# A post-norm transformer kernel on one core: the residual's shift, routing's constants and the order of the mixed steps

## Chip, core and metric

One core of a Trainium2 chip runs the whole program. The metric is the device time of one execution in microseconds. Three runs of the kernel before took 1273.75, 1274.88 and 1276.64 us; the median is 1274.88.

## What is computed

4096 tokens of width 128 go through four layers, each with a residual and a norm:

```python
x = _layernorm(x + _L0_attn_ref(x, ...))   # attention over the 16 heads of one token
x = _layernorm(x + _L0_ffn_ref(x, ...))    # feed-forward, silu(gate) * up, hidden 384
x = _layernorm(x + _L1_attn_ref(x, ...))   # eight blocks, below
x = _layernorm(x + _L1_ffn_ref(x, ...))    # 64 experts, top 8, plus a shared one

for i in range(8):                         # a block of _L1_attn_ref
    residual = x
    Q = elu(x @ Wq[i] + bq[i]) + 1
    K = elu(x @ Wk[i] + bk[i]) + 1
    value = x @ Wv[i] + bv[i]
    KV = einsum('nsh,nsh->nh', K, value); Ksum = sum(K, axis=1)
    V = Q * KV[:, None, :] / (Q * Ksum[:, None, :] + 1e-6)
    x = _ln(gelu(V @ Wo[i] + bo[i]) + residual, ln1_s[i], ln1_b[i])
    residual = x
    x = _ln(gelu(gelu(x @ W1[i] + b1[i]) @ W2[i] + b2[i]) + residual, ln2_s[i], ln2_b[i])
```

## The kernel before

The tokens are eight chunks of 512, one for each sequence, and a chunk is four tiles of 128. Activations that matmuls read lie transposed (width on the partitions) in `xt`; the norms are computed token-major. The first attention is a stage of its own (to about 183 us). Then `stage_bcd` runs the feed-forward, the blocks and the routing as one software pipeline over steps `s` from -4 to 75. Each engine has its own program with the same loop over `s`; the order inside one step of an engine is the order of the `if`s in its source, and semaphores bind the engines.

`chunk(s, lag)` is the feed-forward chunk that is `lag` steps into its work: lag 0 the hidden products (`gate_up`, `ffn_hidden`), 1 the down product and the residual sum (L757, L1192), 2 the norm, 3 the return into `xt`, 4 a copy. So chunk 7 starts at s = 3 and the feed-forward norm (`B`) ends at s = 5. `item(s, lag)` is the block item n = s - lag, that is block n // 8 and chunk n % 8, for 64 items: lag 0 the q, k, v products (L728, L730, L732) with their exponentials and products, A_WO = 1 the Wo product (L696), A_N1 = 2 the first norm (`L1`), A_W1 = 3 the W1 products (L685), A_W2 = 4 the W2 products (L805), A_N2 = 5 the second norm (`L2`), A_RET = 6 its return into `xt`. `mixed` steps (s = 0 to 4) have both kinds of work. From s = 64 on the routing's steps run beside the last block items.

The parts of a norm are helpers: `norm_fwd` (transposes on TensorE, L429), `norm_stats` (VectorE, L436 sums and L441), `norm_rstd` (GpSimd, L447 and the power L449), `norm_apply` (VectorE, L456), `norm_back` (transposes, L465). L1 reads its residual sum from SBUF (`c_third`) and writes `c_third`; L2 reads PSUM and writes `kept`, the residual in `base`. A trace row of L456 names its output: c_third is the first norm of a block, base the second.

GpSimd's step, in the order of its source: L1's rstd, the shift of the residual (L1397, `kept += ln2_b`), the multiply of q and z (L1413), rstd of B, the sum with the W2 product (L1435), L2's rstd, the sum with the Wo product (L1447), the scale of the residual (L1453, `kept *= ln2_s`).

Other lines used below: L1152, L1154, L1173, L1178, L1180 (VectorE: q and k features), L1249 (VectorE: k*v with its sum, which frees the v bank for the next L732), L1126 (VectorE: bias of Wo), L1231 (VectorE: first norm's scale and shift into `xt`), L936 and L1011 (ScalarE: gelu of Wo and of W2), L1119 (VectorE: feed-forward hidden product).

`d_constants` (15 instructions on VectorE, L1094 to L1111) makes tables that only the routing and the experts read; it runs at the start of step 8. GpSimd's eight copies into `fold` (L1389) wait for it at step 9. SyncE loads a block's weights when the last shift of two blocks ago is counted in `res_done`.

Of the kernel before, what the change touches and what calls it, by code (L numbers as in the profile page):

```python
# [9 lines left out]
ALU = mybir.AluOpType  # L10
# [466 lines left out]
def stage_bcd(nc, k, a):  # L477
# [10 lines left out]
    with ExitStack() as ctx:  # L488
# [602 lines left out]
        def _(dve):  # L1091
            def d_constants():
                dve.wait_ge(made_done, 4)
# [7 lines left out]
                dve.wait_ge(const_done, 7)  # L1101
                dve.tensor_scalar(scale[:], two_i[:].bitcast(F32), pplus[:], None, ALU.mult).then_inc(const_done, 1)
                dve.tensor_reduce(same_e[:], k.ident[:].rearrange("p (a e) -> p e a", e=HALF), AX.X, ALU.add).then_inc(const_done, 1)
                dve.tensor_reduce(fold_r[:].rearrange("p (q a) -> p q a", q=2), k.ident[:].rearrange("p (a m q) -> p q a m", m=HALF // 2, q=2), AX.X, ALU.add)\
# [25 lines left out]
            for s in range(-HEAD, FROM + ROUTE):  # L1130
                r = s - FROM
                shape = [P, TPC * NG, 8, HALF]
                if s == NC:
                    d_constants()
                mixed = chunk(s, 1) is not None
# [10 lines left out]
                if i := item(s, 0):  # L1146
                    n, g, c = i
                    if c == 0:
                        weights(dve, g)
                        dve.tensor_scalar(b1p[:, g % 2, :], k.wqkv[:, g % 2, 3 * D:3 * D + 2], 1.0, None, ALU.add).then_inc(b1p_done, 1)  # L1150
                    dve.wait_ge(eq_done, n + 1)
                    dve.tensor_scalar(eq[:], eq[:], 1.0, -1.0, ALU.min, ALU.add).then_inc(eqstep_done, 1)  # L1152
                    dve.wait_ge(eqstep_done, 2 * n + 1)
                    dve.tensor_scalar(eq[:], eq[:], 1.0, None, ALU.add).then_inc(eqstep_done, 1)  # L1154
                if (c := of(r, 0, NC)) is not None:
                    dve.wait_ge(fwd_done, c + 1)
# [10 lines left out]
                if (i := item(s, A_N1)) and not mixed:  # L1167
                    n, g, c = i
                    norm_apply(dve, k, L1, n, c)
                if i := item(s, 0):  # L1170
                    n, g, c = i
# [3 lines left out]
                    if c == 0:  # L1175
# [5 lines left out]
                                             accum_out=ksum[:, c:c + 1]).then_inc(kf_done, 1)  # L1181
                if (c := chunk(s, 2)) is not None:
                    norm_stats(dve, k, B, c, c)
                if (c := chunk(s, 0)) is not None:
                    ffn_hidden(c, 0)
                if (c := chunk(s, 2)) is not None:
                    norm_apply(dve, k, B, c, c)
                if (c := chunk(s, 1)) is not None:
                    dve.wait_ge(down_done, c + 1)
                    if c >= 2:  # L1190
                        dve.wait_ge(B.fwd_done, c - 1)
                    dve.tensor_tensor(B.y[:, c % 2, :], b_g[:], k.xt[:, at(c)], ALU.add).then_inc(B.y_ready, 1)  # L1192
                if (i := item(s, A_N1)) and mixed:
                    n, g, c = i
                    norm_stats(dve, k, L1, n, c)
                if (c := chunk(s, 0)) is not None:
                    ffn_hidden(c, 1)
                    out_bias(s)
                    ffn_hidden(c, 2)
                if (i := item(s, A_N1)) and mixed:  # L1200
                    n, g, c = i
                    norm_apply(dve, k, L1, n, c)
                if (c := of(r, 2, NC)) is not None:
                    dve.wait_ge(pos8_done, c + 1)
# [172 lines left out]
        def _(pool):  # L1377
# [5 lines left out]
            for s in range(-HEAD, FROM + ROUTE):  # L1383
                r = s - FROM
                if s == NC + 1:
                    pool.wait_ge(const_done, 10)
# [4 lines left out]
                if (i := item(s, A_N1)) and not mixed:  # L1391
                    n, g, c = i
                    norm_rstd(pool, k, L1, n, c)
                if (i := item(s, A_RET + 1)) and i[1] < BLOCKS - 1:
                    n, g, c = i
                    pool.wait_ge(res_done, 2 * n + 1)
                    pool.tensor_tensor(kept[:, c, :, :], kept[:, c, :, :], column(g, 2), ALU.add).then_inc(res_done, 1)  # L1397
                if (c := of(r, 0, NC)) is not None:
# [8 lines left out]
                    pool.wait_ge(rstd_done, c + 1)  # L1407
                    pool.tensor_tensor(nmr[:, c % 2, :], nmean[:], rstd[:, c % 2, :], ALU.mult).then_inc(nmr_done, 1)
                if i := item(s, A_WO):
                    n, g, c = i  # L1410
                    pool.wait_ge(z_done, n + 1)
                    done(pool, wo_done, s, A_WO + 2)
                    pool.tensor_tensor(qz[:, c % 2, :], qf[:, c % 2, :], z[:], ALU.mult).then_inc(qz_done, 1)  # L1413
                if (c := chunk(s, 2)) is not None:
                    norm_rstd(pool, k, B, c, c)
# [15 lines left out]
                if i := item(s, A_W2):  # L1431
                    n, g, c = i
                    pool.wait_ge(g2_done, n + 1)
                    done(pool, L2.fwd_done, s, A_W2 + 2)
                    pool.tensor_tensor(L2.y[:, c % 2, :], g2[:], k.xt[:, at(c)], ALU.add).then_inc(L2.y_ready, 1)  # L1435
                if i := item(s, A_N2):
                    n, g, c = i
                    norm_rstd(pool, k, L2, n, c)
# [109 lines left out]
```

## Time and profile before

| | us |
|---|---|
| median of three runs | 1274.88 |
| the profiled execution | 1275.38 |
| its span, first to last instruction | 1273.7 |
| TensorE matmuls busy | 1164.2 (91%) |
| VectorE busy | 1062.2 (83%) |
| ScalarE busy | 817.0 (64%) |
| GpSimd busy | 834.2 (65%) |

The mean granted TensorE clock is 0.956 of full speed. Rows of a timeline give the start, the duration, the engine, the line, the operation, output and inputs, how many instructions are merged (x4), and in brackets the engine's idle time before them with what ended it. Where a row merges several instructions, the duration reaches from the first's start to the last's end. Matmuls of 128x512 in float32 appear as pairs. The profile counts a waiting VectorE instruction as busy once it is issued, so blocking inside an instruction shows as a longer duration.

### The profile page before, as it was taken

To read this page: it belongs to the slowest core of one execution; us is meant where nothing else is said; L and a number is where in the kernel's file an instruction comes from. 1 tells how busy PE (TensorE), PEld (TensorE's weight loads), DVE (VectorE), ACT (ScalarE), POOL (GpSimd) and SP (SyncE) were. 2 spreads that over 40 slices of the span, in tenths; PEclk is the share of its full clock that TensorE was granted. 3 is DMA by queue.
4 is the path that set the end of the run, shared out by engine and by line. 5 is a ranking of instruction groups with operands and counts; after the bars stand their busy time and mean duration, and the time that the engine had idled before them with its cause. 6 is when DMAs were issued, how large, how long until landed. Compare 5 with 4: busy or idle time off the path is not lost. (4 is left out here: it accounts for less than half of the span.)

```text
span 1273.7 us, 19691 instructions
## 1 busy us (share of the span) xinstructions
PE 1164.2 (91%) x5353; PEld 725.8 (57%) x5353; DVE 1062.2 (83%) x3409; ACT 817.0 (64%) x1346; POOL 834.2 (65%) x960
## 2 busy tenths in 40 slices
PE   6999979987979999999999999999999997579967
PEld 5888854444445555555555555555555555548967
DVE  6999955765889999999999999999999987856446
ACT  2444433664857878878878778778787785634435
POOL 4887750233567777777767777777677775647775
PEclk9999999998989999999999999999999998769769
DMA  2000013000000200200200200200110020436553
GB/s 93 2 1 2 2 49 147 1 1 0 1 1 1 98 1 1 98 0 1 98 0 1 92 7 1 80 19 1 62 42 1 1 78 6 59 80 192 170 181 93
DMA packets 43036, 56.12 MB, mean 44 GB/s; under 512 B 13701, under 2 KB 32615, under 8 KB 42928
## 3 DMA queue, kind: packets, MB, share of 16 engines
q1 hardware_dynamic: 35760, 43.05, 10.9%
q0 software_dynamic: 7168, 11.81, 3.2%
q8 instruction: 45, 0.74, 0.2%
q14 instruction: 63, 0.52, 0.1%
HBM read 40.94 MB, written 24.66 MB: 52 GB/s over the span
## 5 line engine op out<-in xcount | busy, mean ns | idle before, releaser
L685 PE MATMUL bank<-xt,wf 128*128 128x512 f32 x512 | 245.2, 602 | 1.6 <-ACT c_second L925 1.5
L805 PE MATMUL bank<-c_second,wf 128*128 128x512 f32 x512 | 232.1, 596 | 4.2 <-DVE c_fifth L1192 4.2
L925 ACT ACTIVATE c_second<-bank,wf 128x512 f32<-128x512 f32 x256 | 167.8, 681 | 96.8 <-PE bank L685 90.4
L456 DVE TENSOR_SCALAR c_third<-c_third,c_ln_mv,c_ln_rstd 128x128 f32<-128x128 f32 x256 | 180.3, 764 | 9.5 <-POOL c_ln_rstd L449 4.8
L805 PEld LDWEIGHTS bank<-c_second,wf 128*128 128x128 f32 x512 | 92.9, 191 | 97.9 <-issue 97.9
L449 POOL TENSOR_TENSOR c_ln_rstd<-c_ln_var,mhalf 128x4 f32<-128x4 f32 x128 | 130.8, 1022 | 10.0
L685 PEld LDWEIGHTS bank<-xt,wf 128*128 128x128 f32 x512 | 88.7, 193 | 66.9 <-issue 64.8
L1447 POOL TENSOR_TENSOR c_third<-c_third,base 128x512 f32<-128x512 f32 x64 | 81.2, 1268 | 60.7 <-ACT c_third L936 60.7
L1413 POOL TENSOR_TENSOR c_first<-c_first 128x512 f32<-128x512 f32 x64 | 81.6, 1275 | 51.2 <-ACT c_first L974 51.0
L1435 POOL TENSOR_TENSOR c_third<-c_third,xt 128x512 f32<-128x512 f32 x64 | 82.0, 1282 | 48.1 <-ACT c_third L1011 48.1
L456 DVE TENSOR_SCALAR base<-bank,c_ln_mv,c_ln_rstd 128x128 f32<-128x128 f32 x256 | 87.4, 405 | 12.9 <-POOL c_ln_rstd L449 6.5
L447 POOL TENSOR_TENSOR c_ln_var<-c_ln_mv,eps 128x4 f32<-128x4 f32 x128 | 27.4, 214 | 99.0 <-DVE c_ln_mv L441 99.0
L696 PEld LDWEIGHTS bank<-c_wo_kv,c_first 128*128 128x128 f32 x512 | 67.7, 193 | 34.0 <-issue 34.0
L951 ACT ACT_TABLE_LOAD x65 | 83.4, 1283 | 1.2
L989 ACT ACT_TABLE_LOAD x65 | 83.4, 1283 | 1.2
L936 ACT ACTIVATE c_third<-c_third 128x512 f32<-128x512 f32 x64 | 40.3, 630 | 62.7 <-DVE c_third L1126 62.7
L1397 POOL TENSOR_TENSOR base<-base,c_third 128x512 f32<-128x512 f32 x56 | 71.2, 1272 | 0.0
L1453 POOL TENSOR_TENSOR base<-base,c_third 128x512 f32<-128x512 f32 x56 | 71.1, 1270 | 0.0
L216 PE MATMUL bank<-ident,a_prod 128*128 128x128 f32 x512 | 63.7, 279 | 7.4 <-issue 4.5
L696 PE MATMUL bank<-c_wo_kv,c_first 128*128 128x128 f32 x512 | 68.0, 276 | 1.8 <-DVE c_fifth L1192 1.8
L732 PE MATMUL bank<-xt,wqkv 128*128 128x512 f32 x128 | 66.3, 600 | 0.0
L730 PE MATMUL bank<-xt,wqkv 128*128 128x512 f32 x128 | 66.2, 599 | 0.0
(228 smaller groups left out, 2791.8 us busy)
## 6 DMA issues: line engine op xcount, KB each, us to landing
contrib<-zeros SPq DMA_DIRECT2D x32, 512.0 KB, 5.5
c_first<-in_wgu SPq DMA_DIRECT2D x32, 192.0 KB, 2.6
c_first<-in_wd SPq DMA_DIRECT2D x32, 96.0 KB, 2.7
wf<-in_w SPq DMA_DIRECT2D x8, 258.0 KB, 3.0
wf<-in_w SPq DMA_DIRECT2D x8, 256.5 KB, 3.0
xt<-in_xt SPq DMA_DIRECT2D x8, 256.0 KB, 5.7
rows<-base SPq DMA_DIRECT2D x8, 256.0 KB, 5.0
out<-c_third SPq DMA_DIRECT2D x32, 64.0 KB, 2.4
```

The costliest lines, as they stand in the source:

```text
L449: pool.tensor_tensor(L.rstd[:, c % 2, :], L.var[:], k.mhalf[:], ALU.pow).then_inc(L.rstd_done, 1)
L456: ts = dve.tensor_scalar(L.xn[:, c % L.ring, j, :], L.tile(c, j), L.mv[:, j, 0:1], L.rstd[:, c % 2, j:j + 1], ALU.subtract, ALU.mult)
L685: pe.matmul(b_h[j % 2][:], k.wf1[:, g % 2, j * P:(j + 1) * P], k.xt[:, at(c)], start=True, stop=True).then_inc(hp_done, 1)
L696: mm = pe.matmul(b_g[:, j * D:(j + 1) * D], qz[:, c % 2, j * TILE:(j + 1) * TILE], wo_kv[:, c % 2, :], start=True, stop=True)
L805: mm = pe.matmul(b_g[:], k.wf2[:, g % 2, j * D:(j + 1) * D], h[:, c % 2, j, :], start=j == 0, stop=j == NF - 1)
L925: act.activation(h[:, c % 2, j, :], b_h[j % 2][:], ACT.Gelu_apprx_tanh, bias=k.wf1[:, g % 2, FF + j:FF + j + 1]).then_inc(hg_done, 1)
L951: act.preload_act_table_set(EXP_LN_SET)
L989: act.preload_act_table_set(GELU_SET)
L1397: pool.tensor_tensor(kept[:, c, :, :], kept[:, c, :, :], column(g, 2), ALU.add).then_inc(res_done, 1)
L1413: pool.tensor_tensor(qz[:, c % 2, :], qf[:, c % 2, :], z[:], ALU.mult).then_inc(qz_done, 1)
L1435: pool.tensor_tensor(L2.y[:, c % 2, :], g2[:], k.xt[:, at(c)], ALU.add).then_inc(L2.y_ready, 1)
L1447: pool.tensor_tensor(chunks(L1.y[:, c % 2, :]), chunks(g1), kept[:, c, :, :], ALU.add).then_inc(L1.y_ready, 1)
```

## The change

On GpSimd the shift of the residual (L1397) moves from behind the first norm's rstd to behind the second residual sum (L1435), ahead of the second norm's rstd. `d_constants` is split in two; the halves run at the ends of VectorE's steps -3 and -2, and the `fold` copies move to step -1. In the mixed steps VectorE applies the first norm ahead of the third hidden product instead of behind it. In steps 4 and 5, which have a feed-forward norm but no hidden products (`ending`), VectorE takes its sums ahead of the q and k products and applies it later, behind the down product's sum (step 4) or the first norm (step 5), and GpSimd computes its rstd ahead of L1413.

```diff
-            def d_constants():
+            def slot_constants():
                 dve.wait_ge(made_done, 4)
...
                 dve.tensor_scalar(scale[:], two_i[:].bitcast(F32), pplus[:], None, ALU.mult).then_inc(const_done, 1)
+
+            def expert_constants():
                 dve.tensor_reduce(same_e[:], k.ident[:].rearrange("p (a e) -> p e a", e=HALF), AX.X, ALU.add).then_inc(const_done, 1)
...
-                if s == NC:
-                    d_constants()
...
+                ending = chunk(s, 0) is None and chunk(s, 2) is not None
+                if ending:
+                    norm_stats(dve, k, B, chunk(s, 2), chunk(s, 2))
                 if (c := of(r, 0, NC)) is not None:
...
                     norm_apply(dve, k, L1, n, c)
+                if ending and not mixed:
+                    norm_apply(dve, k, B, chunk(s, 2), chunk(s, 2))
...
-                if (c := chunk(s, 2)) is not None:
+                if (c := chunk(s, 2)) is not None and not ending:
                     norm_stats(dve, k, B, c, c)
                 if (c := chunk(s, 0)) is not None:
                     ffn_hidden(c, 0)
-                if (c := chunk(s, 2)) is not None:
+                if (c := chunk(s, 2)) is not None and not ending:
                     norm_apply(dve, k, B, c, c)
...
                     dve.tensor_tensor(B.y[:, c % 2, :], b_g[:], k.xt[:, at(c)], ALU.add).then_inc(B.y_ready, 1)
+                if (c := chunk(s, 2)) is not None and ending and mixed:
+                    norm_apply(dve, k, B, c, c)
...
                     out_bias(s)
+                if (i := item(s, A_N1)) and mixed:
+                    n, g, c = i
+                    norm_apply(dve, k, L1, n, c)
+                if (c := chunk(s, 0)) is not None:
                     ffn_hidden(c, 2)
-                if (i := item(s, A_N1)) and mixed:
-                    n, g, c = i
-                    norm_apply(dve, k, L1, n, c)
+                if s == 1 - HEAD:
+                    slot_constants()
+                if s == 2 - HEAD:
+                    expert_constants()
...
-                if s == NC + 1:
+                if s == 3 - HEAD:
                     pool.wait_ge(const_done, 10)
...
-                if (i := item(s, A_RET + 1)) and i[1] < BLOCKS - 1:
-                    n, g, c = i
-                    pool.wait_ge(res_done, 2 * n + 1)
-                    pool.tensor_tensor(kept[:, c, :, :], kept[:, c, :, :], column(g, 2), ALU.add).then_inc(res_done, 1)
...
+                if (c := chunk(s, 2)) is not None and chunk(s, 0) is None:
+                    norm_rstd(pool, k, B, c, c)
                 if i := item(s, A_WO):
...
-                if (c := chunk(s, 2)) is not None:
+                if (c := chunk(s, 2)) is not None and chunk(s, 0) is not None:
                     norm_rstd(pool, k, B, c, c)
...
                     pool.tensor_tensor(L2.y[:, c % 2, :], g2[:], k.xt[:, at(c)], ALU.add).then_inc(L2.y_ready, 1)
+                if (i := item(s, A_RET + 1)) and i[1] < BLOCKS - 1:
+                    n, g, c = i
+                    pool.wait_ge(res_done, 2 * n + 1)
+                    pool.tensor_tensor(kept[:, c, :, :], kept[:, c, :, :], column(g, 2), ALU.add).then_inc(res_done, 1)
                 if i := item(s, A_N2):
```

## Rows read from the trace of the kernel before

**Rows 1.** Windows: stretch, length, busy us (instructions) by engine, clock, DMA share, GB/s

```profile
253.00:319.00 66.00, 53.05 (x167) 26.42 (x167) 42.18 (x152) 34.16 (x46) 23.19 (x29) 0.92 0.00 1
394.00:1022.00 628.00, 614.96 (x2182) 325.53 (x2181) 598.43 (x1930) 502.12 (x676) 453.23 (x467) 1.00 0.09 31
```

**Rows 2.** Timeline of one regular step, 653 to 667 us, all engines

```profile
653.79 1.05 PE L696 MATMUL bank<-c_wo_kv,c_first 128*128 128x128 f32 x8
...
655.73 0.63 ACT L936 ACTIVATE c_third<-c_third 128x512 f32<-128x512 f32 x1 [1.05 <-DVE c_third L1126]
655.82 1.37 DVE L456 TENSOR_SCALAR base<-bank,c_ln_mv,c_ln_rstd 128x128 f32<-128x128 f32 x4
...
657.10 0.74 DVE L1249 SCALAR_TENSOR_TENSOR c_first<-bank,wqkv,c_first 128x512 f32<-128x512 f32 x1
...
657.67 1.27 POOL L1453 TENSOR_TENSOR base<-base,c_third 128x512 f32<-128x512 f32 x1
...
658.12 1.02 PE L732 MATMUL bank<-xt,wqkv 128*128 128x512 f32 x2
658.67 0.15 DVE L439 COPY c_ln_mark<-c_ln_st 128x1 f32<-128x1 f32 x1
...
660.46 1.27 POOL L1397 TENSOR_TENSOR base<-base,c_third 128x512 f32<-128x512 f32 x1
660.52 3.02 DVE L456 TENSOR_SCALAR c_third<-c_third,c_ln_mv,c_ln_rstd 128x128 f32<-128x128 f32 x4
...
662.20 1.26 POOL L1413 TENSOR_TENSOR c_first<-c_first 128x512 f32<-128x512 f32 x1 [0.47 <-ACT c_first L974]
...
663.69 0.63 PE L465 MATMUL bank<-ident,c_third 128*128 128x128 f32 x4 [0.24 <-DVE c_third L456]
...
664.20 1.26 POOL L1435 TENSOR_TENSOR c_third<-c_third,xt 128x512 f32<-128x512 f32 x1 [0.74 <-ACT c_third L1011]
...
666.56 0.20 POOL L447 TENSOR_TENSOR c_ln_var<-c_ln_mv,eps 128x4 f32<-128x4 f32 x1 [1.10 <-DVE c_ln_mv L441]
```

**Rows 3.** Timeline of the last step ahead of routing, 1021 to 1029 us

```profile
1021.02 1.02 PE L732 MATMUL bank<-xt,wqkv 128*128 128x512 f32 x2
...
1022.09 0.20 POOL L447 TENSOR_TENSOR c_ln_var<-c_ln_mv,eps 128x4 f32<-128x4 f32 x1 [0.26 <-DVE c_ln_mv L441]
...
1022.31 3.60 PE L805 MATMUL bank<-c_second,wf 128*128 128x512 f32 x8
...
1023.42 1.12 DVE L456 TENSOR_SCALAR c_third<-c_third,c_ln_mv,c_ln_rstd 128x128 f32<-128x128 f32 x4
...
1028.34 1.05 PE L696 MATMUL bank<-c_wo_kv,c_first 128*128 128x128 f32 x8
```

**Rows 4.** Timeline of steps 7 to 11, around the constants

```profile
334.25 3.60 PE L805 MATMUL bank<-c_second,wf 128*128 128x512 f32 x8
...
344.92 1.32 DVE L1094 SCALAR_TENSOR_TENSOR c_far_tri<-ident,tri 128x128 bf16<-128x128 f32 x1
...
348.94 0.80 DVE L436 BATCH_NORM_STATS2 c_ln_st<-c_third 128x6 f32<-128x128 f32 x4
...
356.29 1.08 PE L465 MATMUL bank<-ident,c_third 128*128 128x128 f32 x4 [5.68 <-DVE c_third L456]
...
364.89 1.82 POOL L1389 CAST c_fold<-c_fold_r 128x16 bf16<-128x16 f32 x8
...
393.52 3.60 PE L805 MATMUL bank<-c_second,wf 128*128 128x512 f32 x8
```

**Rows 5.** Timeline of the mixed steps, long gaps on TensorE (the first, at 258.98, is like 275.33)

```profile
275.33 0.63 PE L465 MATMUL bank<-ident,c_third 128*128 128x128 f32 x4 [1.96 <-DVE c_third L456]
...
289.87 5.37 PE L805 MATMUL bank<-c_second,wf 128*128 128x512 f32 x8 [4.19 <-DVE c_fifth L1192]
...
310.71 0.66 PE L429 MATMUL bank<-ident,c_third 128*128 128x128 f32 x4 [3.82 <-DVE base L456]
```

**Rows 6.** Timeline of the feed-forward's step -2: a hidden product

```profile
207.80 0.69 DVE L1119 TENSOR_TENSOR c_fourth<-c_sixth,bank 128x512 f32<-128x512 f32 x1 [1.08 <-PE bank L672]
```

More of the change, by code:

```diff
@@ L1198, in _ @@
                     out_bias(s)
-                    ffn_hidden(c, 2)
                 if (i := item(s, A_N1)) and mixed:
@@ L1202, in _ @@
                     norm_apply(dve, k, L1, n, c)
+                if (c := chunk(s, 0)) is not None:
+                    ffn_hidden(c, 2)
+                if s == 1 - HEAD:
+                    slot_constants()
+                if s == 2 - HEAD:
+                    expert_constants()
                 if (c := of(r, 2, NC)) is not None:
```

## The prediction

> **What bounds the kernel now.** I read the busy shares of stretches first. In the block loop's regular part TensorE is busy 615 of 628 us at a granted clock of 1.00; in the stretch where feed-forward chunks and block steps are mixed it is busy 53 of 66 us at 0.92 [rows 1]. So time in the regular part can come only from how often a step repeats, and in the mixed part from TensorE's gaps. Then I read one regular step in order of time [rows 2] and set beside it the last step before routing, which has no shift of the residual (L1397) [rows 3].
>
> One step takes 12.09 us: the W2 products (L805) start at 393.52 [rows 4] and 52 steps later at 1022.31 [rows 3], 628.79 / 52. What should TensorE alone need? From the v product (L732) to the Wo product (L696) it is 7.32 us without a gap (1021.02 to 1028.34) [rows 3], and from L696 to L732 4.33 us (653.79 to 658.12) [rows 2]: 11.65 us. The missing 0.44 us lies ahead of the transposes of the first norm (L465 from c_third), which wait for VectorE's norm (L456) [rows 2].
>
> Why is that norm late? Its four instructions start 0.06 us behind GpSimd's L1397 and take 3.02 us, until GpSimd's next multiply (L1413) is nearly done [rows 2]. In the last step, where L1397 is absent, the same four take 1.12 us [rows 3]. The reader is to see 1.9 us of blocking on VectorE, from two SBUF-to-SBUF operations of two engines that meet.
>
> **Part 1: L1397 moves.** It ran 56 times (56 items of seven blocks), just where L456 starts. It now comes behind the second residual sum (L1435) and ahead of the second norm's rstd (L447). No instruction is added. What it frees: L456 takes 1.12 instead of 3.02 us and ends ahead of L1413. Its slack to the transposes, 0.44 us short now, becomes about 1.5 us long. TensorE could then run at 11.65 us a step.
>
> What is late next? GpSimd is idle 1.10 us ahead of L447 today, waiting for VectorE's sums [rows 2]. In the new order VectorE is 1.9 us earlier, but GpSimd has L1397 (1.27 us) in front. Behind L447 stand its power (L449), VectorE's second norm (L456 into base), then k*v (L1249), and TensorE's v product L732 of the next chunk waits for L1249, whose bank it writes. Is there slack at L732? L1249 starts at 657.10 and L732 at 658.12; L730 and L732 take turns of 0.86 us, and the weight load of L732 is already held until L1249 is done. I take the slack as zero. So this chain, with L1397 in it, sets the pace:
> - from the gelu of the Wo product (L936, 655.73) through ScalarE's queue to its gelu of the W2 product and the sum behind it (L1435, 664.20): 8.47 us. L1435 itself 1.26, L1397 1.27 [rows 2];
> - L447 to the start of a norm behind it: 1.33 (1022.09 to 1023.42) [rows 3];
> - second norm to L1249: 1.28 (655.82 to 657.10); L1249 to L732: 1.02 [rows 2];
> - L732 to L696: 7.32 [rows 3]; L696 to L936: 1.94 (653.79 to 655.73) [rows 2].
> The sum is 23.89 us. The chain leaves in one step and is back two steps later, so it allows a step of 11.95 us. That is more than TensorE's 11.65 and less than today's 12.09. GpSimd itself has room: its last idle stretch shrinks, none of its queue is full. Gain: 56 x 0.14 = 7.8 us. Bounds: 56 x 0.44 = 24.6 us if this chain is shorter than I read it, 0 if it is 0.14 longer. I take the middle value because every term is a row.
>
> The freed slot is narrow. L1413 starts 6.47 us behind L936 (655.73 to 662.20), the norm 4.79 (660.52) [rows 2]. With 1.12 us for it, and some 0.2 for the second norm that is now later, it ends about 0.4 us ahead of L1413. If it slipped into L1413, the old collision would be back for that one multiply, at up to 1.27 us on VectorE, of which some 1 us has cover.
>
> Which waits stand behind the moved add? The y sum two steps later needs its result, and the next block's weights are issued by SyncE when a block's last add is done. Both come about 5 us later within the same step (660.46 against 665.5); the loads are needed two steps on, 24 us away. I cost that at nothing; with no cover it would be 5 us at each of six block changes.
>
> A rule speaks against the new place. Row first: VectorE's short SBUF copy L439 stands beside L1397 there. Its like for the first norm takes 0.15 us today inside GpSimd's L1453 (657.67 to 658.94), so it isn't blocked [rows 2]. The Trainium skill (SBUF — State Buffer, the section on the shared port pair) says a VectorE operation in a two-port mode or with two SBUF inputs and a GpSimd operation take the pair for a whole instruction, and the loser fully blocks. By that rule the 3.02 us are explained, which the trace bears out, and L439 could be held by L1397 in its new place for up to 1.27 us; that is one way into the last rival below.
>
> **Part 2: the constants leave the block loop.** VectorE's constants run from 344.92 to 348.94, 4.0 us, in a step of the regular loop, and the 8 copies on GpSimd (1.82 us) in the next. The first norm then waits so long that TensorE idles 5.68 us [rows 4]. Cost today: from 334.25 to 393.52 are four steps in 59.27 us; at 12.09 they would be 48.36. So 10.9 us go. (Some of it is the lower clock behind the gap, already in this count.)
>
> In their new place, among the feed-forward chunks, VectorE's instructions come behind the third hidden product of two steps, about 2 us each (half of 4.0). There VectorE idles 1.08 us ahead of a hidden product [rows 6], and its delay reaches TensorE through the next up-projection, which waits for that product. Two steps, each 0.5 us past the cover: I take 1.0 us. Bounds: 0, if the other gaps of a step hide it, and 4.0 us if nothing does. The copies on GpSimd have cover in a stage where GpSimd is nearly idle.
>
> **Part 3: the mixed steps.** TensorE's gaps there are 1.96, 1.96, 4.19 and 3.82 us, ahead of the first norm's transposes (twice alike, one row stands), of the W2 products and of the second norm's forward transposes [rows 5]: 11.9 us.
> - First two: the norm now precedes the third hidden product (0.69 us [rows 6], plus the wait for its silu). I estimate that the first gap shrinks by 1.0, with rstd then the last, and the second, which starts from an earlier norm, to nothing: 2.9.
> - Third: W2 waits for L1192, behind the feed-forward norm's apply (1.37 us, as for the second norm [rows 2]) and the wait for its rstd (1.33 [rows 3]). Both now come after L1192: 2.7.
> - Fourth: the feed-forward norm's sums come ahead of the k and q work and its rstd ahead of GpSimd's multiply; by the same two terms 2.7 of 3.82 go.
> That is 8.3 us of idle. The products behind the third gap took 5.37 us for eight [rows 5] against 3.60 at full clock [rows 3]: 1.77 us of low clock, and the fourth gap is followed by the like. With shorter gaps I count 1.7 us back. Sum: 10.0 us. Bounds: 4, if each gap is filled by the next wait, and 14, all idle and both slow stretches.
>
> **Sum.** 10.9 - 1.0 + 10.0 + 7.8 = 27.7 us. The profiled execution took 1275.38 us for its span of 1273.7, so 1.7 lies around it, and the median is 1274.88, 0.5 lower. 1275.38 - 27.7 = 1247.7; against the median 1247.2. I say 1247. Routing, the experts and the last sums are not touched and only start earlier.
>
> **Rivals.** A change under 0.2% (2.5 us) can't be told from none here.
> - The add is hidden (20%). TensorE sets the step at 11.65. For it: GpSimd's idle time ahead of L447, 1.10 us, is nearly the add's 1.27 [rows 2]. Against: the zero slack at L732. Gain 19.9 + 24.6 = 44.5: 1231.
> - The steps stay at 12.09 (18%): the chain is 0.3 us longer per two steps, or the norm slips into L1413. Gain 19.9: 1255. If half of part 3 is missing too: 1260.
> - Slower (4%): the moved add is exposed in full and the norm's blocking stays, because the norm meets L1413 instead. Each step is then 12.09 + 1.27 = 13.36: 56 x 1.27 = 71, less 19.9, so 1326. It decides from 0.36 us a step on (19.9 / 56). Against it are the 1.10 us of idle ahead of L447 [rows 2] and the 1.12 us norm beside the same L1413 in the last step [rows 3].
> - The change doesn't do what it says (1%): 1275.
> My forecast holds 57%. The range goes from 1230, with the hidden add, to 1260, with the steps unchanged; beyond lie the slower case and a little of each tail. Faster 95%, same 1%, slower 4%.
>
> **What would show it.** Right: L456 into c_third at about 1.12 us for four in the regular steps, the W2 products 11.9 to 12.0 us apart, TensorE's wait moved from L465 to L732 with VectorE's L1249 as its releaser, and L447 of the second norm starting straight behind L1397. Part 2 is right if steps 8 and 9 are like the others and the feed-forward steps at 200 to 220 us grow by about 1 us. Part 3 is right if the four gaps sum to under 4 us. Wrong: steps of 11.65, or no wait at L732; L456 still near 3 us; a gap over 3 us ahead of L805 or L429.

## The result and the profile after

The changed kernel took 1243.77 us (median of four runs, 1242.13 to 1244.61) against 1274.48 for the kernel before beside it: a ratio of 0.9758, 95% interval 0.9745 to 0.9770. The forecast was 1247, its range 1230 to 1260. The profiled execution of the changed kernel took 1244.57 us, its span is 1242.8, which is 30.9 less than before. Lines have moved: L1397 is now L1449, L1413 is L1423, L1435 is L1445, L1447 is L1461, L1119 is L1121, L1126 is L1128, L1192 is L1197, L1249 is L1261, L1231 is L1243.

First the windows: stretch, length, then busy us (instructions) of TensorE, its weight loads, VectorE, ScalarE and GpSimd, the clock, the DMA share and GB/s. The first row is the start of the feed-forward, the second answers to the first of [rows 1], the third covers the regular steps.

```profile
183.80:192.40 8.60, 8.59 (x12) 3.31 (x13) 1.38 (x2) 2.16 (x4) 1.11 (x3) 0.64 0.92 332
...
253.00:319.00 66.00, 57.47 (x202) 29.35 (x203) 49.74 (x179) 41.72 (x56) 28.32 (x35) 1.00 0.00 1
...
394.00:990.00 596.00, 592.42 (x2103) 311.24 (x2103) 506.14 (x1862) 487.33 (x652) 451.76 (x451) 1.00 0.09 32
```

In the mixed stretch the granted clock is now 1.00 (0.92 before), and in the regular steps VectorE is busy 85% of the time (506.14 / 596.00) instead of 95% (598.43 / 628.00 in [rows 1]) with the same work.

Where the 30.9 us went, by the same instruction in both traces:

| stretch | before | after | difference |
|---|---|---|---|
| up to the first feed-forward product | 185.61 | 183.81 | -1.80 |
| from there to the first Wo product | 54.61 | 55.97 | +1.36 |
| to the W2 products of step 7 (mixed steps) | 94.03 | 84.23 | -9.80 |
| steps 7 to 11 (constants before) | 59.27 | 47.51 | -11.76 |
| the 52 steps 11 to 63 | 628.79 | 619.06 | -9.73 |
| from the W2 products of step 63 to the end | 251.39 | 252.22 | +0.83 |

The first and last rows lie in code that the change leaves alone; the runs of the kernel before scatter by 2.9 us. The mixed steps' row hides a second thing, which windows of just that stretch show (the kernel before, then the changed one):

```profile
240.22:334.25 94.03, 79.47 (x258) 40.02 (x259) 61.76 (x222) 55.31 (x74) 35.92 (x44) 0.95 0.00 1
239.78:324.01 84.23, 75.11 (x258) 37.92 (x259) 62.75 (x222) 55.12 (x74) 36.00 (x44) 1.00 0.00 1
```

TensorE's idle time fell by 5.4 us (14.56 to 9.12), and the same 258 products took 4.4 us less (79.47 to 75.11) at a granted clock of 1.00 instead of 0.95.

Two regular steps of the changed kernel, from one late v product (L732) to the next. They answer to [rows 2].

```profile
644.11 1.13 PE L732 MATMUL bank<-xt,wqkv 128*128 128x512 f32 x2
...
645.07 0.60 PE L465 MATMUL bank<-ident,base 128*128 128x128 f32 x4
...
645.50 3.60 PE L805 MATMUL bank<-c_second,wf 128*128 128x512 f32 x8
...
647.18 2.09 DVE L456 TENSOR_SCALAR c_third<-c_third,c_ln_mv,c_ln_rstd 128x128 f32<-128x128 f32 x4 [0.91 <-POOL c_ln_rstd L449]
...
647.93 1.27 POOL L1423 TENSOR_TENSOR c_first<-c_first 128x512 f32<-128x512 f32 x1 [0.78 <-ACT c_first L974]
...
651.61 1.05 PE L696 MATMUL bank<-c_wo_kv,c_first 128*128 128x128 f32 x8
...
653.54 0.63 ACT L936 ACTIVATE c_third<-c_third 128x512 f32<-128x512 f32 x1 [1.05 <-DVE c_third L1128]
...
655.00 0.73 DVE L1261 SCALAR_TENSOR_TENSOR c_first<-bank,wqkv,c_first 128x512 f32<-128x512 f32 x1
...
657.23 3.60 PE L805 MATMUL bank<-c_second,wf 128*128 128x512 f32 x8
...
658.70 1.12 DVE L456 TENSOR_SCALAR c_third<-c_third,c_ln_mv,c_ln_rstd 128x128 f32<-128x128 f32 x4 [0.45 <-POOL c_ln_rstd L449]
...
661.25 0.69 ACT L1011 ACTIVATE c_third<-bank,wf 128x512 f32<-128x512 f32 x1
...
662.02 1.26 POOL L1445 TENSOR_TENSOR c_third<-c_third,xt 128x512 f32<-128x512 f32 x1 [0.72 <-ACT c_third L1011]
...
663.24 1.26 POOL L1449 TENSOR_TENSOR base<-base,c_third 128x512 f32<-128x512 f32 x1
...
664.47 0.20 POOL L447 TENSOR_TENSOR c_ln_var<-c_ln_mv,eps 128x4 f32<-128x4 f32 x1
...
665.80 1.37 DVE L456 TENSOR_SCALAR base<-bank,c_ln_mv,c_ln_rstd 128x128 f32<-128x128 f32 x4 [0.76 <-POOL c_ln_rstd L449]
...
667.08 0.74 DVE L1261 SCALAR_TENSOR_TENSOR c_first<-bank,wqkv,c_first 128x512 f32<-128x512 f32 x1
...
667.89 0.30 PEld L732 LDWEIGHTS bank<-xt,wqkv 128*128 128x128 f32 x2 [0.97 <-DVE c_first L1261]
667.89 1.12 PE L732 MATMUL bank<-xt,wqkv 128*128 128x512 f32 x2
```

Follow it: the late L732 at 644.11 makes L696 late, then L936, ScalarE's queue to L1011, L1445, L1449, L447, the second norm, L1261, and again L732 at 667.89. That is 23.78 us for two steps. The weight load of a late L732 waits 0.97 us for L1261, which is the wait that the prediction asked for; it comes in every second step. The L732 in between (655.93) is on time. So steps come in two lengths, about 11.73 and 12.06 us in turn, 11.905 on average (619.06 / 52). L447 starts straight behind L1449, without idle time, as the prediction asked. The first norm takes 1.12 us in one step and 2.09 in the other, where it still meets L1423.

TensorE's gaps in the mixed steps, and the one that answers to none of before:

```profile
257.49 0.63 PE L465 MATMUL bank<-ident,c_third 128*128 128x128 f32 x4 [0.91 <-DVE c_third L456]
...
271.44 0.63 PE L465 MATMUL bank<-ident,c_third 128*128 128x128 f32 x4 [0.91 <-DVE c_third L456]
...
283.37 3.67 PE L805 MATMUL bank<-c_second,wf 128*128 128x512 f32 x8 [1.39 <-DVE c_fifth L1197]
...
289.34 0.63 PE L465 MATMUL bank<-ident,c_third 128*128 128x128 f32 x4 [2.29 <-DVE c_third L456]
...
302.15 0.66 PE L429 MATMUL bank<-ident,c_third 128*128 128x128 f32 x4 [0.97 <-DVE base L456]
```

The four gaps of [rows 5] fell from 11.9 to 4.2 us (the prediction had asked for under 4), and a new one of 2.29 us stands ahead of L465 in step 4, where the feed-forward norm's apply now stands ahead of the first norm's sums.

### The profile page after: what moved, and what is told of

It reads as the page before. It is cut to its first block and busy times, and to the rows that moved or that the text cites. A ratio compares the mean times of both kernels' runs of the same rounds, so it can differ in the third digit from the quotient of the medians.

```text
span 1242.8 us, 19691 instructions
## 1 busy us (share of the span) xinstructions
PE 1157.8 (93%) x5353; PEld 719.2 (58%) x5353; DVE 980.6 (79%) x3409; ACT 820.5 (66%) x1346; POOL 848.9 (68%) x960
## 5 line engine op out<-in xcount | busy, mean ns | idle before, releaser
L685 PE MATMUL bank<-xt,wf 128*128 128x512 f32 x512 | 241.4, 594 | 1.6 <-ACT c_second L925 1.5
L449 POOL TENSOR_TENSOR c_ln_rstd<-c_ln_var,mhalf 128x4 f32<-128x4 f32 x128 | 141.4, 1105 | 10.0
L1423 POOL TENSOR_TENSOR c_first<-c_first 128x512 f32<-128x512 f32 x64 | 81.7, 1277 | 77.7 <-ACT c_first L974 77.7
L456 DVE TENSOR_SCALAR c_third<-c_third,c_ln_mv,c_ln_rstd 128x128 f32<-128x128 f32 x256 | 100.0, 454 | 38.7 <-POOL c_ln_rstd L449 37.8
L1445 POOL TENSOR_TENSOR c_third<-c_third,xt 128x512 f32<-128x512 f32 x64 | 82.3, 1286 | 46.3 <-ACT c_third L1011 46.3
L1461 POOL TENSOR_TENSOR c_third<-c_third,base 128x512 f32<-128x512 f32 x64 | 81.3, 1270 | 37.1 <-ACT c_third L936 36.6
L696 PEld LDWEIGHTS bank<-c_wo_kv,c_first 128*128 128x128 f32 x512 | 67.0, 191 | 33.3 <-issue 33.3
L936 ACT ACTIVATE c_third<-c_third 128x512 f32<-128x512 f32 x64 | 40.3, 630 | 59.2 <-DVE c_third L1128 59.2
L732 PE MATMUL bank<-xt,wqkv 128*128 128x512 f32 x128 | 68.5, 617 | 3.9 <-DVE c_first L1261 0.5
L1449 POOL TENSOR_TENSOR base<-base,c_third 128x512 f32<-128x512 f32 x56 | 71.3, 1273 | 0.0
L696 PE MATMUL bank<-c_wo_kv,c_first 128*128 128x128 f32 x512 | 67.7, 275 | 1.8 <-DVE c_fifth L1197 1.8
L1128 DVE TENSOR_TENSOR c_third<-bank,c_third 128x512 f32<-128x512 f32 x64 | 43.9, 686 | 31.7 <-PE bank L696 31.7
L447 POOL TENSOR_TENSOR c_ln_var<-c_ln_mv,eps 128x4 f32<-128x4 f32 x128 | 35.4, 276 | 46.2 <-DVE c_ln_mv L441 46.2
```

The lines of the kernel that those rows point to most:

```text
L449: pool.tensor_tensor(L.rstd[:, c % 2, :], L.var[:], k.mhalf[:], ALU.pow).then_inc(L.rstd_done, 1)
L456: ts = dve.tensor_scalar(L.xn[:, c % L.ring, j, :], L.tile(c, j), L.mv[:, j, 0:1], L.rstd[:, c % 2, j:j + 1], ALU.subtract, ALU.mult)
L685: pe.matmul(b_h[j % 2][:], k.wf1[:, g % 2, j * P:(j + 1) * P], k.xt[:, at(c)], start=True, stop=True).then_inc(hp_done, 1)
L696: mm = pe.matmul(b_g[:, j * D:(j + 1) * D], qz[:, c % 2, j * TILE:(j + 1) * TILE], wo_kv[:, c % 2, :], start=True, stop=True)
L1461: pool.tensor_tensor(chunks(L1.y[:, c % 2, :]), chunks(g1), kept[:, c, :, :], ALU.add).then_inc(L1.y_ready, 1)
```

## The experiments

**The three parts alone.** First the shift's move alone:

```diff
-                if (i := item(s, A_RET + 1)) and i[1] < BLOCKS - 1:
...
-                    pool.tensor_tensor(kept[:, c, :, :], kept[:, c, :, :], column(g, 2), ALU.add).then_inc(res_done, 1)
...
+                if (i := item(s, A_RET + 1)) and i[1] < BLOCKS - 1:
...
+                    pool.tensor_tensor(kept[:, c, :, :], kept[:, c, :, :], column(g, 2), ALU.add).then_inc(res_done, 1)
                 if i := item(s, A_N2):
```

> The kernel before with the move of the residual's shift alone; constants and mixed steps stay. Theory: the first norm is freed from the blocking, and the chain through GpSimd and L1249, which comes back after two steps, sets a step of 11.9 us in place of 12.09: 56 x 0.18 = about 10 us faster, 1264.5, and rows with the constants' gap still there. Rival (the regular steps gained from something else in the change): under 3 us, over 1271.

Measured: 1261.35 us, ratio 0.9895 (0.9878 to 0.9911), 13.0 us faster than the 1274.31 beside it. Steps of 11.72 and 12.07 us in turn: the theory holds. The extra 3 us lie beside the constants: steps 9 to 10 are 12.48 us apart where they were 16.01. The norm there ran beside three GpSimd operations in a row (L1397, L1413, L1435) and now meets one:

```profile
368.88 2.13 DVE L456 TENSOR_SCALAR c_third<-c_third,c_ln_mv,c_ln_rstd 128x128 f32<-128x128 f32 x4 [1.34 <-POOL c_ln_rstd L449]
```

Before, the same four took 3.98 us. So this part and the constants' part gain some of the same time.

The constants alone:

```diff
-                if s == NC:
-                    d_constants()
...
+                if s == 1 - HEAD:
+                    slot_constants()
+                if s == 2 - HEAD:
+                    expert_constants()
...
-                if s == NC + 1:
+                if s == 3 - HEAD:
                     pool.wait_ge(const_done, 10)
```

> The kernel before with the constants and the fold copies in their new place alone. Theory: steps 8 to 10 lose 10.9 us of excess, the feed-forward steps gain 1.4 us: 9.5 us faster, 1265. The regular steps stay at 12.09 us. Rival (the gap in step 8 only hides another wait): under 5 us, over 1269.5.

Measured: 1264.77 us, ratio 0.9928 (0.9909 to 0.9946), 9.5 us faster. The step of 18.97 us became 12.60 and the next, 16.01 before, 12.09; the others stay at 12.09.

The order of the mixed steps alone, with the shift and the constants where they were (the core of the edit):

```diff
+                ending = chunk(s, 0) is None and chunk(s, 2) is not None
+                if ending:
+                    norm_stats(dve, k, B, chunk(s, 2), chunk(s, 2))
...
+                if (c := chunk(s, 2)) is not None and ending and mixed:
+                    norm_apply(dve, k, B, c, c)
                 if (i := item(s, A_N1)) and mixed:
...
-                    ffn_hidden(c, 2)
                 if (i := item(s, A_N1)) and mixed:
...
+                if (c := chunk(s, 0)) is not None:
+                    ffn_hidden(c, 2)
...
+                if (c := chunk(s, 2)) is not None and chunk(s, 0) is None:
+                    norm_rstd(pool, k, B, c, c)
```

> The kernel before with the new order in the mixed steps alone. Theory: 9.8 us faster, 1264.5, with TensorE's four gaps at about 0.9, 0.9, 1.4 and 1.0 us and a new one of 2.3 us ahead of L465 in step 4; the constants' gap and the regular steps as before. Rival (the gaps went because the constants' place changed what precedes them): under 5 us.

Measured: 1266.31 us, ratio 0.9938 (0.9921 to 0.9954), 8.0 us faster. Its step from 4 to 5 is that of the changed kernel: 14.20 us against 14.21. Each part gains by itself. The sum of the three, 13.0 + 9.5 + 8.0 = 30.5, is close to the whole change's 30.7, but that is partly chance. By the rows, steps 7 to 11 are shorter by 3.8, 10.2 and 1.0 us in the three runs, 15.0 together, against 11.8 in the whole change: the parts overlap by 3.2 us there. The start of the feed-forward, up to the first Wo product, was 1.0 to 1.2 us longer in the second and third of these traces and 0.2 in the first; it scatters whichever parts are in (below), and it hides some of that.

**Who sets the pace of the regular steps?** The shift one place further, behind the second norm's rstd:

```diff
+                if i := item(s, A_N2):
...
+                    norm_rstd(pool, k, L2, n, c)
                 if (i := item(s, A_RET + 1)) and i[1] < BLOCKS - 1:
...
-                if i := item(s, A_N2):
...
-                    norm_rstd(pool, k, L2, n, c)
```

> The changed kernel with the shift of the residual one place further on, behind the second norm's rstd. Theory: the shift leaves the chain of 23.8 us in two steps, which falls to about 22.5, that is 11.3 a step; TensorE then sets the step at 11.65 us, all steps alike instead of 11.73 and 12.06 in turn: 56 x 0.26 = 14 us faster than the changed kernel, about 1230. Rival (the pace is set by the chain of one step over the first norm): the shift now delays the sum L1461 and with it the first norm by up to 1.27 us, the step goes to 12.1 or more, 1255.

Measured: 1230.69 us, ratio 0.9660 (0.9644 to 0.9677) to the kernel before. Every step from 7 to 63 is 11.65 us. The rows of one step show why it costs nothing there: the shift (here L1452) ends just as the Wo gelu that L1461 needs is ready (L936, 647.08 to 647.71).

```profile
645.13 0.20 POOL L447 TENSOR_TENSOR c_ln_var<-c_ln_mv,eps 128x4 f32<-128x4 f32 x1
645.41 1.02 POOL L449 TENSOR_TENSOR c_ln_rstd<-c_ln_var,mhalf 128x4 f32<-128x4 f32 x1
646.41 1.28 POOL L1452 TENSOR_TENSOR base<-base,c_third 128x512 f32<-128x512 f32 x1
...
647.08 0.63 ACT L936 ACTIVATE c_third<-c_third 128x512 f32<-128x512 f32 x1 [0.93 <-DVE c_third L1128]
...
647.79 1.27 POOL L1461 TENSOR_TENSOR c_third<-c_third,base 128x512 f32<-128x512 f32 x1
```

The shift in the changed kernel's place, cut to 4 columns:

```diff
-                    pool.tensor_tensor(kept[:, c, :, :], kept[:, c, :, :], column(g, 2), ALU.add).then_inc(res_done, 1)
+                    pool.tensor_tensor(kept[:, c, :, 0:1], kept[:, c, :, 0:1], column(g, 2)[:, :, 0:1], ALU.add).then_inc(res_done, 1)
```

> The changed kernel with the shift of the residual cut from 512 columns to 4 (one for each tile); what it leaves out is the shift of the other 508. It measures what the shift in its new place costs by itself. Theory: the chain is shorter by about 1.1 us in two steps and TensorE sets the step at 11.65: about 14 us faster than the changed kernel, 1230. Rival (the new place is free, something else sets 11.9): no difference, 1243.

Measured: 1230.14 us, ratio 0.9644 (0.9628 to 0.9660); all steps 11.65 us. The shift in its new place costs 14 us, and moving it on gives all of that back.

The shift made twice:

```diff
+        twice, twice_done = ctx.enter_context(nc.sbuf_tensor("c_twice", [P, 2, TPC, D], F32)), sem("twice_done")
...
+                    pool.tensor_tensor(twice[:, c % 2, :, :], kept[:, c, :, :], column(g, 2), ALU.add).then_inc(twice_done, 1)
                     pool.tensor_tensor(kept[:, c, :, :], kept[:, c, :, :], column(g, 2), ALU.add).then_inc(res_done, 1)
```

> The changed kernel with the same sum made twice, the first time into a buffer that nobody reads, 56 times 1.22 us more on GpSimd. Theory (the chain returns after two steps): half of it in each step, 11.91 + 0.61 = 12.52 us, 56 x 0.61 = 34 us slower than the changed kernel, 1278. Rival one (a chain of one step): 56 x 1.22 = 68 us slower, 1312. Rival two (hidden): under 5 us.

Measured: 1305.55 us, ratio 1.0237 (1.0220 to 1.0255); steps of 12.93 us, all alike. My expectation fell; the first rival was nearer. The trace names a second chain that comes back after one step (L733, L966, L1012 and L1262 here are L732, L965, L1011 and L1261 of the changed kernel; the shift is L1451):

```profile
662.43 1.12 PE L733 MATMUL bank<-xt,wqkv 128*128 128x512 f32 x2 [0.90 <-DVE c_first L1262]
...
663.39 0.60 PE L465 MATMUL bank<-ident,base 128*128 128x128 f32 x4
...
664.03 0.78 ACT L966 ACTIVATE xt<-bank,ln 128x512 f32<-128x512 f32 x1 [0.69 <-PE bank L465]
...
667.48 0.69 ACT L1012 ACTIVATE c_third<-bank,wf 128x512 f32<-128x512 f32 x1
...
669.47 1.28 POOL L1450 TENSOR_TENSOR c_twice<-base,c_third 128x512 f32<-128x512 f32 x1
...
670.70 1.28 POOL L1451 TENSOR_TENSOR base<-base,c_third 128x512 f32<-128x512 f32 x1
...
673.27 1.36 DVE L456 TENSOR_SCALAR base<-bank,c_ln_mv,c_ln_rstd 128x128 f32<-128x128 f32 x4 [1.45 <-POOL c_ln_rstd L449]
...
675.36 1.12 PE L733 MATMUL bank<-xt,wqkv 128*128 128x512 f32 x2 [0.95 <-DVE c_first L1262]
```

The late v product holds the return's transposes (L465 from base), which ScalarE's copy into `xt` waits for (0.69 us idle), and that copy stands in ScalarE's queue ahead of the W2 gelu. From 662.43 to 675.36 is 12.93 us with two shifts. Less one (1.23 us from start to start) it is 11.70, just under the 11.89 a step of the two-step chain. The changed kernel's own rows give the same: from the late L732 (644.11) to the next L1261 (655.00) it is 10.89 us, and a held L732 starts 0.81 us behind L1261 (667.08 to 667.89), 11.70 together. So the two chains lie 0.2 us apart. By this sum (an estimate; the doubled shift is the only longer one that was run) the one-step chain leads from 0.4 us more on GpSimd, with the whole of every further delay in each step.

Then the other direction, a shift of 384 columns:

```diff
-                    pool.tensor_tensor(kept[:, c, :, :], kept[:, c, :, :], column(g, 2), ALU.add).then_inc(res_done, 1)
+                    pool.tensor_tensor(kept[:, c, :, 0:96], kept[:, c, :, 0:96], column(g, 2)[:, :, 0:96], ALU.add).then_inc(res_done, 1)
```

> The changed kernel with the shift of the residual cut to 384 of 512 columns (it leaves out the shift of the others), about 0.3 us shorter on GpSimd. Theory: the chain that comes back after two steps (23.8 us) falls by 0.3, so a step by 0.15 us: 11.75, two lengths in turn, 56 x 0.15 = 8.4 us faster than the changed kernel, 1235.5. Rival (a chain of one step, as the 12.93 us of the doubled shift suggest): a step falls by the whole 0.3 and meets TensorE's 11.65 at once, all steps alike, 14 us faster, 1230.

Measured: 1233.10 us, ratio 0.9666 (0.9646 to 0.9686). Its steps are 11.65 and 11.67 us in turn (average 11.66). Neither expectation was right: the step is nearly TensorE's 11.65, with a trace of two lengths in turn as the two-step chain has them, and it fell by 0.24 us where I said half of 0.27. The rest is in the chain's other terms:

```profile
628.45 1.02 PE L732 MATMUL bank<-xt,wqkv 128*128 128x512 f32 x2
...
631.10 1.12 DVE L456 TENSOR_SCALAR c_third<-c_third,c_ln_mv,c_ln_rstd 128x128 f32<-128x128 f32 x4 [0.45 <-POOL c_ln_rstd L449]
...
635.77 1.05 PE L696 MATMUL bank<-c_wo_kv,c_first 128*128 128x128 f32 x8
...
637.59 0.63 ACT L936 ACTIVATE c_third<-c_third 128x512 f32<-128x512 f32 x1 [0.93 <-DVE c_third L1128]
```

From L732 to L696 it is 7.32 us here and 7.50 in the changed kernel, from L696 to L936 1.82 against 1.93. In the changed kernel's late step the products behind a held weight load come 0.96 us on instead of 0.86, and the first norm is so late that it meets L1423, which pushes VectorE's queue. My reading is that these 0.29 us are lost only while the chain is late, and go with it; no run isolates them.

**Is it the length of GpSimd's operation that holds the norm?** The kernel before, the shift in its old place (L1397), cut to 4 columns:

```diff
-                    pool.tensor_tensor(kept[:, c, :, :], kept[:, c, :, :], column(g, 2), ALU.add).then_inc(res_done, 1)
+                    pool.tensor_tensor(kept[:, c, :, 0:1], kept[:, c, :, 0:1], column(g, 2)[:, :, 0:1], ALU.add).then_inc(res_done, 1)
```

> The kernel before with the shift of the residual in its old place but cut to 4 of 512 columns (it leaves out the shift of the others). It tells the blocking's length from the order of the queue. Theory: VectorE's norm is held for as long as GpSimd's operation runs, so it falls from 3.02 to about 1.3 us and TensorE sets 11.65 us a step: 56 x 0.44 = 24.6 us and 2 to 4 us more around the constants, 1247. Rival (the norm is slow for another reason, or GpSimd's order sets the step): a norm of 2 us or more and over 1262.

Measured: 1248.23 us, ratio 0.9779 (0.9761 to 0.9798). The queue's order is that of before, and the norm is free:

```profile
647.72 0.20 POOL L1397 TENSOR_TENSOR base<-base,c_third 128x4 f32<-128x4 f32 x1
647.80 1.11 DVE L456 TENSOR_SCALAR c_third<-c_third,c_ln_mv,c_ln_rstd 128x128 f32<-128x128 f32 x4
```

All steps away from the constants are 11.65 us. So the order of GpSimd's queue alone costs nothing; the 0.44 us a step came with the length of the operation in that place, and the norm's row (1.11 us beside 0.20, 3.02 in [rows 2] beside the full shift) points to the overlap. The four instructions of that 3.02 us row, read one by one in the trace of the kernel before, show which were held. The first takes 1.29 us and ends at 661.81, just behind L1397's end at 661.73; the second and third take 0.34 each; the fourth takes 1.30 and ends at 663.55, just behind L1413's end at 663.46. For the step's length, the cut also frees a microsecond of GpSimd's queue, and this run doesn't part the two.

**The constants' new place.** All of them ahead of the first hidden product:

```diff
             dve.tensor_scalar(fw, k.wffn[:], 1.0 / 127.0, None, ALU.mult).then_inc(fw_done, 1)
+            slot_constants()
+            expert_constants()
...
-                if s == 1 - HEAD:
-                    slot_constants()
-                if s == 2 - HEAD:
-                    expert_constants()
...
-                if s == 3 - HEAD:
+                if s == -HEAD:
                     pool.wait_ge(const_done, 10)
```

> The changed kernel with all constants ahead of the first hidden product, where VectorE idles 3.6 us, and the fold copies in step -4. Theory: the 1.4 us that they cost among the feed-forward chunks go, at most 0.5 us come back by a later first hidden product: 1 us faster than the changed kernel, 1242.5. Rival (start-up is slow there, TensorE's clock is still low): up to 3 us slower.

Measured: 1245.51 us, ratio 0.9774 (0.9757 to 0.9790), not told apart from the changed kernel's 0.9758. The gain that I expected had nothing to come from: in the changed kernel the constants cost nothing. From the first gate product of chunk 1 to the first Wo product it is 47.37 us with them, and was 47.36 without:

```profile
192.41 1.02 PE L669 MATMUL bank<-xt,c_side 128*128 128x512 f32 x2
...
239.78 1.13 PE L696 MATMUL bank<-c_wo_kv,c_first 128*128 128x128 f32 x8 [0.78 <-DVE c_fifth L1197]
```

With the constants ahead of the first hidden product that stretch is 47.72 us, 0.35 longer. This trace also has the long form of the step from 4 to 5, 15.89 us against 14.21 in the changed kernel's, which comes in two lengths whatever the constants' place (last section).

The +1.36 us of the table lie ahead of that, where the clock rises from its low level: 8.60 us at 0.64 after, 7.25 us at 0.79 before, on the same instructions and with no constant yet run. The nine other traces with this start-up (all but the two with the constants moved there) scatter over 7.2 to 8.5 us, whichever parts they hold: 7.41 with the shift's move alone, 8.25 with the mixed steps' order alone.

**A faster kernel.** The shift behind the second norm's rstd, and in step 4 the feed-forward norm's apply behind the first norm's sums:

```diff
                 if (i := item(s, A_N1)) and mixed:
                     n, g, c = i
                     norm_stats(dve, k, L1, n, c)
+                if (c := chunk(s, 2)) is not None and ending and mixed:
+                    norm_apply(dve, k, B, c, c)
...
+                if i := item(s, A_N2):
+                    n, g, c = i
+                    norm_rstd(pool, k, L2, n, c)
                 if (i := item(s, A_RET + 1)) and i[1] < BLOCKS - 1:
```

(The old places of both are taken out.)

> The changed kernel with the shift behind the second norm's rstd and, in step 4, the feed-forward norm applied behind the sums of the block's first norm instead of ahead of them. Theory: the gap of 2.29 us ahead of L465 in step 4 falls to about 0.9, and the low clock that follows it in step 4 or 5 (steps of 14.2 or 15.9 us) is avoided in part: 1.5 to 3 us faster than with the shift's place alone (1230.7), 1228.5. Rival (the feed-forward norm, now later, holds up L429 in step 5): no faster, 1230.7 or above.

Measured: 1229.42 us, ratio 0.9628 (0.9608 to 0.9648). The 2.29 us gap is gone altogether:

```profile
285.10 3.67 PE L805 MATMUL bank<-c_second,wf 128*128 128x512 f32 x8 [1.39 <-DVE c_fifth L1197]
288.76 0.63 PE L465 MATMUL bank<-ident,c_third 128*128 128x128 f32 x4
```

Step 4 to 5 takes 11.90 us. In the kernel with the shift's move behind the rstd and the old place of this apply (1230.69 us) it took 15.86, in the changed kernel 14.21, with the same gaps. The gain from step 4 on is 4 us in the traces, but the medians of the two kernels differ by 1.3 and their intervals overlap.

Both of these, and the constants ahead of the first hidden product:

```diff
+            slot_constants()
+            expert_constants()
             for s in range(-HEAD, FROM + ROUTE):
...
-                if (c := chunk(s, 2)) is not None and ending and mixed:
-                    norm_apply(dve, k, B, c, c)
                 if (i := item(s, A_N1)) and mixed:
...
+                if (c := chunk(s, 2)) is not None and ending and mixed:
+                    norm_apply(dve, k, B, c, c)
...
+                if i := item(s, A_N2):
+                    n, g, c = i
+                    norm_rstd(pool, k, L2, n, c)
                 if (i := item(s, A_RET + 1)) and i[1] < BLOCKS - 1:
```

(Again the old places are taken out, and the `fold` copies stand in step -4.)

> As the last, with the constants ahead of the first hidden product as well. Expected by the time of the constants' move alone (no faster): within 1 us of the last kernel. Theory of the constants at nought among the feed-forward chunks: the same; rival (they still cost 1 us there): 1 us faster.

Measured: 1227.98 us, ratio 0.9619 (0.9601 to 0.9638), the fastest, but within the scatter of the last. It beats the changed kernel by 1.4%.

## Why the prediction held, point by point

- **Sum.** Forecast 27.7 us, measured 30.9 in span. The regular steps gave 2.6 us more than forecast, and the constants in their new place cost 1.0 less. The mixed steps were right as a sum only (part 3). Two stretches that the change leaves alone gave 1.0 us net, and the slower start took 1.4 back.
- **Part 1.** The chain was summed to 23.89 us and measured 23.78; the step forecast at 11.95 is 11.905. That it came within 0.11 us is partly luck. A held L732 starts 0.81 us behind L1261, where the sum had 1.02; L732 to L696 is 7.50 us in the late step, where it had 7.32; the two errors cancel. Where the sum took an operation's duration (1.26, 1.27), the next one starts 1.22 to 1.23 us behind it. The two lengths in turn are the mark of a chain that comes back after two steps. Gain 9.7 + 0.7 us (56 steps) against 7.8. What the forecast did not have is the one-step chain, 0.2 us short of the other (twice the shift shows it). With a somewhat longer shift the cost per step would have been twice what the forecast's halving gives.
- **The norm.** 1.12 us for four came out in every second step only; in the others it meets L1423 and takes 2.09. The prediction had the norm start 4.99 us behind L936 (4.79 and 0.2). In the late step it is 5.89 (641.29 to 647.18), since the second norm alone is 0.6 us later. This slip was named, and its cover too: the transposes start 0.48 us behind those ahead of them (L429) instead of 0.44. By the three-quarter shift it has a part in the late step's 0.29 us.
- **Part 2.** Forecast 10.9 us from the four steps; measured 11.76, of which 4 x 0.18 belong to part 1, so 11.0. The 1.0 us in the new place was mis-sized: 0.0 measured. The step that failed is the length of the halves. I took half of 4.0 us for each, and they take 1.04 us (201.53 to 202.57) and 1.54 (209.92 to 211.46). In the old place GpSimd's L1453 and the copy behind it (L1456) ran beside the first two, L1094 and L1095, which took 1.32 and 0.63 us there and take 0.29 and 0.22 here. The cover was there too: the hidden product behind the 1.08 us of idle starts 0.26 us behind the L669 product beside it in both kernels and both steps, with the idle used up in the changed one.

```profile
201.53 0.29 DVE L1094 SCALAR_TENSOR_TENSOR c_far_tri<-ident,tri 128x128 bf16<-128x128 f32 x1
...
202.57 0.88 DVE L436 BATCH_NORM_STATS2 c_ffn_st<-bank 128x6 f32<-128x128 f32 x4
...
207.36 0.69 DVE L1121 TENSOR_TENSOR c_fourth<-c_sixth,bank 128x512 f32<-128x512 f32 x1
```

- **Part 3.** Forecast 10.0, measured 9.8. The terms: first gap 1.0 expected, 1.05 measured; second 1.96 expected, 1.05 measured, as the rstd is the last there too; third 2.7 expected, 2.80 measured; fourth 2.7, measured 2.85. Not foreseen is the new gap of 2.29 us ahead of L465 in step 4. So the idle time gave 5.4 us instead of 8.3, and the clock gave 4.4 instead of 1.7: the sum is right by luck. It rests on one trace, too; with the other length of the step from 4 to 5 (last section) it would be 8.1. The four gaps sum to 4.2 us, just over the mark of 4 that the prediction had set.
- **Rivals.** The hidden add (1231) is what the next place gives, not this one. The slower case never came near. One piece of evidence against it was misread: in the last step L1413 starts at 1025.10, 0.56 us behind the norm's end, so the 1.12 us norm doesn't stand beside it, and where they do meet the norm takes 2.09. Its entry by L439 is excluded: beside L1449 the copy's like takes 0.15 us still, and L447 starts 1.23 us behind L1449.
- **The rule on the shared port pair** (the Trainium skill, SBUF — State Buffer, the section on the shared port pair): by that rule the norm's 3.02 us are two exclusive holds. The trace agrees: 3.02 us beside 1.27 us operations, 1.11 beside one of 0.20 us. For GpSimd's power (L449) the trace agrees in part. It is held where VectorE comes first: 1.02 us alone, mostly 1.28 to 1.30 where L1152 starts with it or up to 0.02 us before, 1.20 beside a running L1154. But in the kernel before it starts 0.05 to 0.09 us ahead of L1152 in all regular steps but one, and then neither is longer (1.02 and 0.43 us), which an exclusive hold would not allow. There the measurement decides.

## To carry to other kernels

When an operation leaves a place, sum the chain through its new place to the wait with no slack, step by step and over as many steps as it takes to come back; here that gave the pace to 0.05 us, with two of its terms off by 0.2 us each in opposite directions. Then look for the second chain and say by how much it is shorter, since that decides what the next microsecond costs. And ask where the queue has idle time that ends later than the moved work would: one place further on, the same operation was free.

## What the runs showed of the hardware

- VectorE's norm from SBUF to SBUF (four of 128x128) is held by a GpSimd operation of 128x512 from SBUF to SBUF: of the four, the one that meets the operation ends with it (1.29 and 1.30 us instead of 0.34). The four took 1.12 us alone, 2.09 with one such operation, 3.02 with two and 3.98 with three. VectorE's norm from PSUM (1.37 us for four) is not touched by GpSimd beside it, nor is its copy of 128x1 (0.15 us).
- The same gap of 2.29 us on TensorE was followed once by full clock (14.21 us from step 4 to 5, clock 1.00) and once by slow products (15.86 us, clock 0.89). Of seven traces with this gap two showed the short step and five the long one (15.86 to 15.89 us). The instructions around it are the same; what decides was not found. Without the gap (two traces) the step took 11.90 us.

```profile
288.34 0.63 PE L465 MATMUL bank<-ident,c_third 128*128 128x128 f32 x4 [2.29 <-DVE c_third L456]
288.80 2.78 PE L685 MATMUL bank<-xt,wf 128*128 128x512 f32 x4
```

These rows are of the kernel with the shift behind the rstd, one with the long step: 2.78 us for four products that take 1.88 at full clock.
